# A decoder layer's attention pipeline: routing in seven sets of groups, one group scattered per step, and another order of the attention work on four engines

**Profile.** The page is one execution under the profiler, slowest core; times in us unless marked ns, Lnnn a source line. Parts: engine busy times, 40 slices in busy tenths (PEclk is TensorE's granted clock), DMA queues, the critical chain, the costliest instruction groups (busy, mean ns, idle before and its releaser), DMA issues.

```text
span 967.1 us, 24324 instructions
## 1 busy us (share of the span) xinstructions
PE 792.4 (82%) x6739; PEld 667.4 (69%) x6739; DVE 671.5 (69%) x1859; ACT 596.4 (62%) x1213; POOL 573.5 (59%) x759
## 2 busy tenths in 40 slices
PE   2578998997999987997867789519999999999960
PEld 1456776675777766775645657409999999999960
DVE  1477999989998998999767888334555455555544
ACT  2357787876788875875836567205666666666630
POOL 7354545555777887786868787553555454544540
PEclk9679999999999998999979889658999999999985
DMA  9921110110111011011202001332222223333339
GB/s 217 393 79 16 17 16 2 16 16 1 26 29 38 26 29 24 27 28 24 48 13 61 12 24 40 116 86 60 69 68 66 68 54 86 104 97 99 100 90 307
DMA packets 125882, 65.13 MB, mean 67 GB/s; under 512 B 65627, under 2 KB 119105, under 8 KB 125536
## 3 DMA queue, kind: packets, MB, share of 16 engines
q1 hardware_dynamic: 106800, 41.15, 17.4%
q0 software_dynamic: 8704, 17.00, 5.4%
q10 hardware_dynamic: 10288, 5.89, 2.1%
HBM read 33.29 MB, written 31.75 MB: 67 GB/s over the span
## 4 chain that ended last, share of the span: by engine, by line
PE 48%; DVE 25%; issue 11%; POOL 7%; ACT 5%; DMA 3%; SPq 0%; DVEq 0%; POOLq 0%; ACTq 0%
PE S L411 14%; PE PT L422 13%; PE bank L584 6%; DVE S L1441 5%; DVE z L1452 4%; PE bank L712 4%; POOL expert_rows L1287 4%; PE S L672 2%; DVE z L1462 2%; PE bank L402 2%; PE bank L590 1%; PE PT L693 1%; DVE kvb L1375 1%; DVE cx L1417 1%; DVE rdn L1415 1%
## 5 line engine op out<-in xcount | busy, mean ns | idle before, releaser
L477 POOL DMA_INDIRECT y_rows<-x_hg,xt x144 | 142.1, 987 | 149.4 <-DVE x_hg L436 130.3
L411 PE MATMUL S<-xtT,hs_hn 128*128 128x128 f32 x1152 | 158.2, 281 | 0.1
L1287 POOL DMA_INDIRECT expert_rows<-row,slot x128 | 132.4, 1035 | 39.9 <-issue 37.1
L422 PE MATMUL PT<-xb_xbeta,z 128*128 128x128 f32 x1152 | 152.9, 276 | 0.0
L411 PEld LDWEIGHTS S<-xtT,hs_hn 128*128 128x128 f32 x1152 | 141.3, 193 | 4.5 <-issue 2.6
L422 PEld LDWEIGHTS PT<-xb_xbeta,z 128*128 128x128 f32 x1152 | 141.1, 193 | 0.0
L463 ACT COPY xb_xbeta<-w_s 128x512 f32 x144 | 89.0, 618 | 77.6 <-PE PT L422 63.5
L712 PE MATMUL bank<-w_s,v 128*64 128x128 f32 (+1 forms) x1536 | 102.5, 282 | 21.6 <-DVE xs L1482 18.0
L443 DVE COPY hs_hn<-w_s 128x512 f32 x144 | 61.6, 428 | 81.0 <-PE S L411 44.7
L465 ACT ACTIVATE z<-S 128x512 f32<-128x512 f32 x144 | 86.0, 597 | 49.4 <-PE S L411 49.4
L712 PEld LDWEIGHTS bank<-w_s,v 128*64 128x64 f32 (+1 forms) x1536 | 86.0, 140 | 33.3 <-issue 27.4
(11 more groups left out here) (188 smaller groups left out, 1519.3 us busy)
## 6 DMA issues: line engine op xcount, KB each, us to landing
xt<-expert_rows SPq DMA_DIRECT2D x144, 65.5 KB, 1.8
y_rows<-zeros SPq DMA_DIRECT2D x16, 512.0 KB, 6.3
xs<-x SPq DMA_DIRECT2D x16, 256.0 KB, 3.9
w_s<-w SPq DMA_DIRECT2D x2, 2048.0 KB, 9.3
qT_cT<-y_rows SPq DMA_DIRECT2D x16, 256.0 KB
w_s<-y_rows SPq DMA_DIRECT2D x16, 256.0 KB, 4.3
out<-w_s ACTq DMA_DIRECT2D x16, 256.0 KB, 5.0
y_rows<-x_hg,xt POOLq DMA_INDIRECT x144, 2.3
```

What stands on the lines that cost most here:

```text
L411: ins = pe.matmul(S[:, slot % 4, c * BLK:(c + 1) * BLK], w1_e[:, slot % 2, c * P:(c + 1) * P], xtT[:, slot % 2, :], start=True, stop=True)
L422: ins = pe.matmul(PT[slot % 2][:, 0:P], hT[:, slot % 4, c * BLK:(c + 1) * BLK], w2_e[:, slot % 2, c * P:(c + 1) * P], start=(c == 0), stop ...
L477: pool.indirect_dma_start(out=y_rows[kt], out_offset=bass.IndirectOffsetOnAxis(ap=xt[:, slot, P:P + 1].bitcast(U32), axis=0), in_=ys[:, sl ...
L1287: pool.indirect_dma_start(out=expert_rows, out_offset=bass.IndirectOffsetOnAxis(ap=slot[:, k % 4, v, n:n + 1], axis=0), in_=row[:, g % ROW ...
```

**Starting point.**

- median of 3 runs: 969.29 us (967.3 to 973.49)
- profiled execution: 968.84 us
- its span in the trace: 967.1 us
- TensorE matrix products busy: 792.4 us (82%)
- TensorE weight loads busy: 667.4 us (69%)
- VectorE busy: 671.5 us (69%)
- ScalarE busy: 596.4 us (62%)
- GpSimd busy: 573.5 us (59%)
- chain that ended last: TensorE 48%, VectorE 25%, issue 11%, GpSimd 7%, ScalarE 5%, DMA 3%

**Reference program.**

```python
x = x + linear_attention(layernorm(x))            # elu + 1 features, per tile of 128 tokens
x = x + cross_attention(layernorm(x), ctx_768)    # 16 heads, softmax over 77 rows
x_flat = layernorm(x).reshape(N, H)               # N = 8192, E = 8, K = 2
top_v, top_i = jax.lax.top_k(softmax(x_flat @ router_w.T), K)
for k in range(K):
    eid = top_i[:, k]
    onehot = jax.nn.one_hot(eid, E, dtype=jnp.int32)
    pos = jnp.take_along_axis(jnp.cumsum(onehot, axis=0), eid[:, None], axis=1)[:, 0] - 1
    slot = jnp.where(pos < C, eid * C + pos, E * C)
    expert_in = zeros.at[slot].add(x_flat).reshape(E, C, H)
    y = gelu(expert_in @ w1) @ w2
    out = out + y[slot] * gate
```

**Modification.** The routing sets become (0,2) (2,5) (5,8) (8,11) (11,13) (13,15) (15,16), seven in place of eight. SCATTER sends one group in each step, but for the steps of groups 12 and 15, which send two. A constant table for the running counts becomes three groups wide. Two parts of the diff:

```diff
@@ -62,16 +62,16 @@
 W_Q, W_K, W_V, W_D, W_Q2, W_O2 = range(6)
 
 
-USES = [("pvT3", 7), ("vA", 6), ("q", 4), ("aoT", 7), ("vB", 6), ("x2", 7), ("kv0", 4), ("pv0", 6), ("kv1", 4),
-        ("nd0", 4), ("nd1", 4), ("xn2T", 5), ("cT", 4), ("xnT", 3), ("hs", 4), ("q2T", 5), ("kp0", 3),
-        ("kp1", 3), ("pvT0", 6), ("pv1", 6), ("xn3T", 7), ("pvT1", 6), ("lg", 7), ("pv2", 6), ("k2T", 4),
-        ("pvT2", 6), ("pv3", 6), ("ranks", 7)]
+USES = [("pvT3", 7), ("vA", 6), ("aoT", 7), ("xnT", 3), ("vB", 6), ("x2", 7), ("kv0", 4), ("kv1", 4),
+        ("nd0", 4), ("nd1", 4), ("pv0", 6), ("xn2T", 5), ("cT", 4), ("q2T", 5), ("hs", 4), ("kp0", 3),
+        ("xn3T", 7), ("pvT0", 6), ("lg", 7), ("pv1", 6), ("q", 3), ("kp1", 3), ("ranks", 7), ("pvT1", 6),
+        ("k2T", 4), ("pv2", 6), ("pv3", 6), ("pvT2", 6)]
 LAST = NG + 7
 
-BATCHES = [(0, 4), (4, 8), (8, 10), (10, 12), (12, 13), (13, 14), (14, 15), (15, 16)]
+BATCHES = [(0, 2), (2, 5), (5, 8), (8, 11), (11, 13), (13, 15), (15, 16)]
 ENDS = {e - 1: k for k, (s, e) in enumerate(BATCHES)}
 ROWS = 8
-SCATTER = {3: [0], 4: [1], 5: [2], 6: [3], 7: [4], 8: [5], 9: [6, 8], 10: [7, 9], 11: [10], 12: [11, 12], 13: [13], 14: [14], 15: [15]}
+SCATTER = {1: [0], 2: [1], 4: [2], 5: [3], 6: [4], 7: [5], 8: [6], 9: [7], 10: [8], 11: [9], 12: [10, 11], 13: [12], 14: [13], 15: [14, 15]}
 
 
 def live(name, g):
@@ -188,7 +188,7 @@
         gap = sb("gap", [P, 4 * T])
         eg = sb("eg", [P, 4 * T])
         eg1 = sb("eg1", [P, 4 * T])
-        begun = sb("begun", [P, 2 * E * 4 * T])
+        begun = sb("begun", [P, 2 * E * 3 * T])
         begun2 = sb("begun2", [P, 2 * E * 2 * T])
         begun1 = sb("begun1", [P, 2 * E * T])
         incl = sb("incl", [P, 2 * E * 4 * T])
...
@@ -1200,7 +1212,7 @@
                                pattern=[[-1, P]], channel_multiplier=1)
             pool.affine_select(out=later[:], in_=later[:], compare_op=ALU.is_ge, fill=0.0, base=-1,
                                pattern=[[-1, P]], channel_multiplier=1)
-            pool.memset(begun[:].rearrange("p (l b) -> p l b", b=4 * T)[:, :, 0], 0.0)
+            pool.memset(begun[:].rearrange("p (l b) -> p l b", b=3 * T)[:, :, 0], 0.0)
             pool.memset(begun2[:].rearrange("p (l b) -> p l b", b=2 * T)[:, :, 0], 0.0)
             pool.memset(begun1[:].rearrange("p (l b) -> p l b", b=T)[:, :, 0], 0.0)
             heads = bmask[:].rearrange("p (h d) -> p h d", d=HD)
@@ -1295,47 +1307,41 @@
             pool.wait_ge(bo_ready, 1)
 
             def body(i):
+                g = i - 7
+                if 0 <= g < NG:
+                    gates(g)
                 g = i - 4
                 if 0 <= g < NG:
                     times_gamma(g)
                     residual1(g)
+                    key_blocks(g, 0)
+                    inverse_root(rs2, shift2, mv2, EPS, moments2, rs2_part, rs2_ready, xn2_ready, g)
+                    key_blocks(g, 1)
+                g = i - 3
+                if 0 <= g < NG:
+                    add_beta(g)
+                g = i - 6
+                if 0 <= g < NG:
+                    inverse_root(rs3, shift3, mv3, EPS, moments3, rs3_part, rs3_ready, xn3_ready, g)
+                g = i - 4
+                if 0 <= g < NG:
+                    keep_x1(g)
+                    key_blocks(g, 2)
+                g = i - 1
+                if 0 <= g < NG:
+                    inverse_root(rs, shift, mv, EPS, moments, rs_part, rs_ready, xn_ready, g)
+                g = i - 2
+                if 0 <= g < NG:
+                    add_bd(g)
+                g = i - 4
+                if 0 <= g < NG:
+                    key_blocks(g, 3)
+                g = i - 3
+                if 0 <= g < NG:
+                    inverse_root(hrs, hshift, hmv, EPS_ATTN_LN, hmoments, hrs_part, hrs_ready, hn_ready, g)
                 g = i - 7
                 if 0 <= g < NG:
-                    gates(g)
-                g = i - 4
-                if 0 <= g < NG:
-                    inverse_root(rs2, shift2, mv2, EPS, moments2, rs2_part, rs2_ready, xn2_ready, g)
-                g = i - 3
-                if 0 <= g < NG:
-                    add_beta(g)
-                g = i - 1
-                if 0 <= g < NG:
-                    inverse_root(rs, shift, mv, EPS, moments, rs_part, rs_ready, xn_ready, g)
-                g = i - 6
-                if 0 <= g < NG:
-                    inverse_root(rs3, shift3, mv3, EPS, moments3, rs3_part, rs3_ready, xn3_ready, g)
-                g = i - 4
-                if 0 <= g < NG:
-                    key_blocks(g, 1)
-                g = i - 2
-                if 0 <= g < NG:
-                    add_bd(g)
-                g = i - 4
-                if 0 <= g < NG:
-                    keep_x1(g)
-                g = i - 3
-                if 0 <= g < NG:
-                    inverse_root(hrs, hshift, hmv, EPS_ATTN_LN, hmoments, hrs_part, hrs_ready, hn_ready, g)
-                g = i - 4
-                if 0 <= g < NG:
-                    key_blocks(g, 2)
-                    key_blocks(g, 3)
-                g = i - 7
-                if 0 <= g < NG:
                     scatter(g)
-                g = i - 3
-                if 0 <= g < NG:
-                    key_blocks(g, 0)
 
             iterations(body)
             ffn_scatter(pool)
@@ -1552,7 +1558,7 @@
                 w = 2 * E * n
                 m, u = use_of("ranks", g)
                 dve.wait_ge(filled[m], u + 1)
-                step(dve.tensor_tensor_scan(incl[:, 0:w], {4 * T: begun, 2 * T: begun2, T: begun1}[n][:, 0:w], bank[m][:, w:2 * w],
+                step(dve.tensor_tensor_scan(incl[:, 0:w], {3 * T: begun, 2 * T: begun2, T: begun1}[n][:, 0:w], bank[m][:, w:2 * w],
                                             0.0, ALU.mult, ALU.add))
                 settle()
                 step(dve.tensor_tensor(incl[:, 0:w].rearrange("p (l b) -> p l b", b=n),
```

More of the change, by code:

```diff
@@ L775, in body @@
                 if 0 <= g < NG:
+                    weights_T(g, 0, 0)
+                    weights_T(g, 0, 1)
+                g = i - 3
+                if 0 <= g < NG:
+                    x_T(g)
+                g = i - 6
+                if 0 <= g < NG:
                     values2_B(g)
+                    weights_T(g, 0, 2)
                 g = i - 7
@@ L781, in body @@
                 if 0 <= g < NG:
-                    scores(g, 3)
-                    weights_T(g, 1, 2)
+                    weights_T(g, 1, 0)
                 g = i - 4
@@ L788, in body @@
                 if 0 <= g < NG:
-                    by_values(g, 0, 0)
-                    by_values(g, 0, 1)
+                    weights_T(g, 1, 1)
                 g = i - 4
@@ L794, in body @@
                     numerators(g, 0)
+                g = i - 6
+                if 0 <= g < NG:
+                    scores(g, 3)
+                g = i - 4
+                if 0 <= g < NG:
                     numerators(g, 1)
@@ L797, in body @@
                 if 0 <= g < NG:
-                    weights_T(g, 2, 0)
+                    by_values(g, 0, 0)
+                    by_values(g, 0, 1)
                 g = i - 5
@@ L801, in body @@
                     x2n_T(g)
+                g = i - 6
+                if 0 <= g < NG:
+                    weights_T(g, 1, 2)
                 g = i - 4
@@ L804, in body @@
                     context_T(g)
-                g = i - 6
+                g = i - 5
                 if 0 <= g < NG:
-                    weights_T(g, 2, 1)
-                g = i - 3
-                if 0 <= g < NG:
-                    x_T(g)
+                    queries2(g)
                 g = i - 4
@@ L813, in body @@
                     attention_out(g)
-                g = i - 5
+                g = i - 6
                 if 0 <= g < NG:
-                    queries2(g)
+                    weights_T(g, 2, 0)
                 g = i - 3
@@ L834, in body @@
                 if 0 <= g < NG:
-                    weights_T(g, 3, 0)
-                    output_T(g, 1)
+                    weights_T(g, 2, 1)
+                    output_T(g, 0)
+                    weights_T(g, 2, 2)
                 g = i - 7
@@ L839, in body @@
                     router(g)
+                g = i - 6
+                if 0 <= g < NG:
+                    by_values(g, 1, 0)
+                    by_values(g, 1, 1)
+                g = i - 3
+                if 0 <= g < NG:
+                    queries(g)
+                    keys_and_values(g, 1)
+                g = i - 6
+                if 0 <= g < NG:
+                    weights_T(g, 3, 0)
+                g = i - 7
+                if 0 <= g < NG:
+                    rank_in_tile(g)
                 g = i - 5
@@ L844, in body @@
                 if 0 <= g < NG:
+                    output_T(g, 1)
                     weights_T(g, 3, 1)
-                    by_values(g, 2, 0)
-                    by_values(g, 2, 1)
+                    weights_T(g, 3, 2)
                 g = i - 4
@@ L852, in body @@
```

(150 more changed lines are left out.)

83 lines of the change are left out of this document (removed).

**Estimate beforehand.** In mid-attention no engine was thought to have much room (VectorE busy 27.55 us, TensorE 27.81 of 30). Minus 23, plus 3, plus 10 and minus 7 took 969.3 − 17 to 952 us, range 936 to 970.

**Effect.** Faster: a run takes 3.4% less time than it did.

The changed kernel takes 935.68 us (median of 4 runs, 934.19 to 938.48), the kernel before 968.44 us beside it. The ratio is 0.966 with a 95% interval of 0.964 to 0.969, so 32.8 us or 3.4% faster. The profiled execution is the longest of the four (938.48 us, span 936.7 us), so the two traces differ by 30.4 us and not by 32.8.

The account below looks back on a forecast made before the run.

Parts of the forecast that it names:

- Double scatters: Attention steps where GpSimd issues sixteen scatters and the next residual comes late: one group per step removes both delays, minus 23 us.
- Tail: After the last normalization: three groups' scatters follow instead of two, since groups 14 and 15 share the last step, plus 10 us.
- Routing: Sets ending at full attention width: about 9 + 9 + 5 + 5 us become 5 + 7 + 7 + 7, about plus 3 us.
- The order: Plain attention steps: new places spread routing, bounding and key blocks among waiting work, 0.7 us in each of ten, minus 7 us.
- The case for a slower kernel: TensorE results arrive behind VectorE's in-order queue, 2 us in each of 14 steps, giving 980 us; slower by over 1%: 0.12.

**Why the prediction was wrong.**

The direction was right and the size was not: 952 us with a range of 936 to 970 was forecast, and 935.7 measured.

**The main cause of the gain is the new order of the lists, and about half of what the order gives with the new sets is that VectorE's operations hardly run beside GpSimd's whole-group sums and products any more.** The new order alone, with the old routing sets and scatter map, took 952.1 us, 18 us less than the kernel before. The new sets and map alone, in the old order, took 968.9, which is no difference. Together they took 935.7, 16 us less than the new order alone. Replacing four whole-group GpSimd operations by powers of five columns, which last about as long or longer, took 18 us away from the kernel before (one run), and 24 us in the old order with the new sets; in the changed kernel it took only 4.7 us away. So with the new sets the order is worth 33 us with these operations and 14 without. What makes up the 14 is not isolated; in the traces, where it is 15.3, 8.1 us lie ahead of the first residual sum.

Point by point:

- *Double scatters, forecast minus 23 us.* The mechanism was right and the size too large. Sending one group per step and changing nothing else took 15.0 us out of the three steps that contained the two held-up ones (122.6 to 107.6 us). Two sets are routed in these steps, and even then the steps took 12.8 us more than three plain ones of 31.6; the forecast had set aside 5 us of the excess for one set. With the new sets, which route one set there, the three steps lost 20.6 us in the old order and, on top of the new order, 24.8 us; in the changed kernel they took 95.0 us.
- *Tail, forecast plus 10 us.* Right. Three groups instead of two are scattered after the last normalization, and the stretch from the last residual sum to the last scatter went from 27.3 to 37.4 us. With four groups there it took 51.8 us.
- *Routing, forecast plus 3 us.* The forecast's own figures, 28 us for the sets before and 26 after, give plus 3 only if the last 5 us before were wholly hidden. The term also hid a large swing. Between the residuals of i = 7 and i = 16 the new sets cost 10.4 us in the old order (302.1 to 312.5 us), but 0.3 us in the new one (290.1 to 290.4), and 2.4 us in the old order with the four GpSimd operations made small. The sum treated sets and order as independent, and they are not.
- *The order, forecast minus 7 us, 0.7 us in each of ten plain steps.* This is the step that failed: the mechanism was mis-sized and misread. In the traces the order measured minus 17.0 us with the old sets and minus 31.7 us with the new ones. The nine steps between the residuals of i = 7 and 16 alone gave minus 12.0 and minus 22.1 us of it. The forecast looked only at idle time, how long VectorE waits in a plain step, and took busy time as fixed. But VectorE's busy time fell from 276.4 to 267.9 us between the residuals of i = 7 and 16, mainly because the bounding of the softmax input went from 39.3 to 29.7 us in 36 instructions. Its mean of 1.01 us over the whole kernel stood in the page before and was not asked about, and the trace before has it at 0.80 us where it ran beside nothing. Waits gave only 3.4 us in that stretch: VectorE's waits for the transposed heads and for the masked state fell from 14.4 to 2.6 us, and two other waits, which were nothing before, came to 11.3 us.
- *Start and drain, not in the forecast.* The first residual sum comes 5.8 us earlier and the drain takes 5.7 us longer. That they cancel is luck.
- *The case for a slower kernel*, TensorE's results arriving behind VectorE's queue for 2 us in each of 14 steps, did not come about: steps without routing took 31.6 to 33.3 us before in the full-width part and 29.4 to 31.8 us after.

The traces show the overlap directly: bounded, the operation that bounds the softmax input, takes 0.80 us beside nothing. It took 1.85 us when a GpSimd sum of 1.28 us had started 0.09 us ahead of it, and when bounded came 0.27 us before the sum it took 0.97 us and the sum 1.84. The Trainium skill, "SBUF — State Buffer", section "Who interferes with whom", says that VectorE and GpSimd share one pair of SBUF ports, that a tensor_scalar of VectorE can run in a two-port mode in which it contends for them, and that the instruction which comes first has the pair to its end while the other blocks. For the whole-group operations the traces agree: the bounded that took 1.85 us ended 0.66 us after the sum beside it. For small GpSimd operations they do not, as the last section shows.

**What to carry to other kernels.**

Before a schedule is judged by idle time, compare the mean duration of equal instructions with their shortest one. Where it is larger on VectorE, look at what GpSimd does at that time: a reordering can shorten busy time as well as waits. A routing or scatter scheme should be timed in the order of work in which it will run, since its gain here was 1 us in the old order and 16 us in the new one. And indirect DMAs on GpSimd are paid wherever nothing else hides them: count how many follow the last piece of work that they depend on.

**What the runs showed of the hardware that was not expected.**

Which of the two engines pays depends on who comes first, and on what the GpSimd instruction is: a long one with little data did not slow bounded (VectorE's bounding of the softmax input, 128x1232), even when it came first. That it is the amount of data, and not the kind of operation, is likely but was not isolated. In the changed kernel 13 of the 64 bounded instructions ran beside GpSimd's power of 128x4 elements, which started at the same moment or up to 0.38 us ahead. All 13 took 0.79 us, as those beside nothing did (0.79 to 0.80). The power paid instead: it took 1.68 or 1.69 us where it started at the same moment (7 cases) and 1.21 where it started 0.38 us ahead (4), but its usual 1.04 where it started 0.08 or 0.13 us ahead (2). Beside one issue of an indirect DMA bounded took 0.79 to 0.82 (19 cases), beside two 0.89 and 1.02. Behind a key block (128x308) that had started 0.39 to 0.46 us before it took 0.90 to 0.96, and beside the product with gamma followed by the first residual (128x512 each) 1.57.

VectorE's sum with both inputs in SBUF (kk, 128x512) is hit as well. In the old order with the four whole-group GpSimd operations made small it took 0.68 us in all nine cases between the residuals of i = 7 and 16; in the old order with the new sets it took up to 2.27 us, 1.28 on the mean of nine.
